# End of attention in a two-stream transformer layer: shifted halves copied by ScalarE, last division ahead of the inverse root, bias addition behind the norm

**Profile.** One profiled execution on the slowest core, in us unless ns is written; L12 is line 12 of the kernel. 1 busy time (PEld: TensorE's weight loads), 2 busy tenths in 40 slices (PEclk: granted clock), 3 DMA queues, 4 the chain that ended last, 5 costly groups with the idle time before them and its releaser, 6 DMA issues.

```text
span 2055.8 us, 34331 instructions
## 1 busy us (share of the span) xinstructions
PE 1649.6 (80%) x10467; PEld 1322.5 (64%) x10467; DVE 1290.6 (63%) x3558; ACT 893.4 (43%) x2340; POOL 809.6 (39%) x715
## 2 busy tenths in 40 slices
PE   7598237766268889889898988889798898989888
PEld 3488235544246668668666866766686686668667
DVE  7378467611267765865775685577658657756855
ACT  2444003021155733743482473257337434824732
POOL 5167310067347521630551263055216305512630
PEclk9765557888689999999999999989999999999999
DMA  5434420064462001000000100400010000001001
GB/s 164 115 121 129 134 84 1 1 155 70 115 204 67 22 21 43 22 11 32 23 22 22 43 22 11 139 12 22 21 43 22 11 32 23 22 21 43 22 11 52
DMA packets 108292, 110.59 MB, mean 54 GB/s; under 512 B 16668, under 2 KB 103440, under 8 KB 108080
## 3 DMA queue, kind: packets, MB, share of 16 engines
q1 hardware_dynamic: 74992, 74.17, 11.9%
q10 hardware_dynamic: 26944, 25.32, 3.7%
q0 software_dynamic: 6144, 8.52, 2.5%
HBM read 68.92 MB, written 39.08 MB: 53 GB/s over the span
## 4 chain that ended last, share of the span: by engine, by line
PE 48%; DVE 11%; issue 6%; ACT 4%; SPq 0%; DMA 0%; ACTq 0%; DVEq 0%; POOL 0%; POOLq 0%
PE layer_bank L124 10%; PE layer_bank L125 10%; PE layer_bank L126 10%; PE layer_bank L2152 4%; PE layer_bank L2139 4%; PE layer_bank L2125 4%; ACT layer_scores L1973 3%; PE layer_bank L2048 2%; DVE layer_o L1795 1%; DVE layer_o L1796 1%; PE layer_bank L2032 1%; PE layer_bank L2066 1%; DVE layer_ss L1757 1%; DVE layer_scores L1725 1%; PE layer_bank L2076 1%
## 5 line engine op out<-in xcount | busy, mean ns | idle before, releaser
L1658 POOL TENSOR_TENSOR layer_along_t<-layer_along_t,layer_scores 128x1024 f32<-128x1024 f32 x64 | 174.0, 2720 | 344.0 <-DVE layer_scores L1726 339.0
L1973 ACT ACTIVATE layer_scores<-layer_scores,layer_nmax 128x256 f32<-128x256 f32 (+1 forms) x512 | 240.2, 475 | 63.0 <-DVE layer_nmax L1822 63.0
L1822 DVE CUSTOM_DVE_ANT_0 layer_scores<-layer_bank,layer_mask 128x256 f32<-128x256 f32 (+1 forms) x512 | 169.1, 386 | 50.4 <-PE layer_bank L2125 45.2
L124 PE MATMUL layer_bank<-layer_wqkv_high,layer_hT 128*128 128x512 f32 x384 | 159.0, 414 | 33.9 <-DVE layer_wqkv_low_r L1711 23.9
L2139 PE MATMUL layer_bank<-keep_ident,layer_scores 128*128 128x128 f32 x896 | 134.9, 292 | 50.8 <-DVE layer_o L1796 24.0
L2004 ACT ACTIVATE layer_scores<-layer_bank,layer_b_g 128x512 f32<-128x512 f32 x96 | 66.0, 688 | 245.9 <-PE layer_bank L126 245.9
L2139 PEld LDWEIGHTS layer_bank<-keep_ident,layer_scores 128*128 128x128 f32 x896 | 100.9, 146 | 94.6 <-issue 35.1
L1677 POOL TENSOR_TENSOR layer_scores<-layer_scores,layer_rden 128x256 f32<-128x256 f32 (+1 forms) x128 | 103.2, 828 | 133.3 <-DVE layer_rden L1769 133.3
L125 PE MATMUL layer_bank<-layer_wqkv_low_r,layer_hT 128*128 128x512 f32 x384 | 153.9, 401 | 0.0
L126 PE MATMUL layer_bank<-layer_wqkv_high,layer_oT 128*128 128x512 f32 x384 | 153.6, 400 | 0.0
L124 PE MATMUL layer_bank<-layer_hT,layer_w_high 128*128 128x512 f32 (+1 forms) x352 | 140.2, 398 | 14.7 <-DVE layer_oT L1810 14.7
(11 more groups left out here) (333 smaller groups left out, 4408.9 us busy)
## 6 DMA issues: line engine op xcount, KB each, us to landing
layer_y<-y SPq DMA_DIRECT2D x18, 512.0 KB, 3.8
mlstm_m<-running_max SPq DMA_DIRECT2D x16, 512.0 KB, 6.7
layer_along_t<-x SPq DMA_DIRECT2D x16, 512.0 KB, 4.5
y<-layer_o ACTq DMA_DIRECT2D x16, 512.0 KB, 3.9
out<-layer_along_t ACTq DMA_DIRECT2D x16, 512.0 KB, 4.5
expert_rows<-router_row ACTq DMA_DIRECT2D x8, 528.0 KB, 4.6
first_ctx<-ctx SPq DMA_DIRECT2D x8, 512.0 KB, 8.8
nrm_x<-x SPq DMA_DIRECT2D x8, 512.0 KB, 9.0
```

Of the source, the lines that this page charges most:

```text
L124: nc.tensor.matmul(out, wh, dh, start=start, stop=False)
L1658: nc.gpsimd.tensor_tensor(T1[i][:], T1[i][:], T2[i], ALU.add).then_inc(*roped.up())
L1822: ins = nc.vector.tensor_tensor_reduce(SM[k % RB][:, c, own, :], psum[:, own, :], mask[:, own, :], -1.0, 3.0e38, ALU.add, ALU.min, nmax[k ...
L1973: ins = nc.scalar.activation(x, x, ACT.Exp, bias=nmax[k % RB][:, c:c + 1], scale=-1.0, accum_out=den[k % RB][:, c:c + 1])
```

**Timings so far.**

| what | value |
|---|---|
| time, median of 3 runs | 2052.1 us (2048.98 to 2053.27) |
| profiled execution | 2057.56 us, its span 2055.8 us |
| busy: TensorE, VectorE, ScalarE, GpSimd | 1649.6, 1290.6, 893.4, 809.6 us |
| TensorE idle at L2139 (transposes of the shares) until VectorE L1796 was done | 24.0 us, 8 times |
| TensorE idle at L2139 until GpSimd L1680 was done | 18.5 us |
| TensorE idle at L124 (first `w1` product) until VectorE L1810 was done | 14.7 us |
| VectorE L1795, normalising a half tile from SBUF | 64 times, 330/339/2312 ns (least, median, most) |
| VectorE L1796, the same from the bank `late` | 64 times, 395/402/542 ns |
| ScalarE copy of a whole bank, L1981, in the last pair | 0.60 us |

**Task.**

```python
def shift_token(t):                       # second half of the features comes from the token before
    t1, t2 = jnp.split(t, 2, axis=-1)
    t2 = jnp.pad(t2, ((0, 0), (1, 0), (0, 0)))[:, :-1]
    return jnp.concatenate([t1, t2], axis=-1)
...
o = local_attention(q, k, v)              # softmax(q k^T) in windows, times v
x = x + o @ wo
h = shift_token(x)
mu = h.mean(-1, keepdims=True)
var = h.var(-1, keepdims=True)
h = (h - mu) / jnp.sqrt(var + 1e-05) * lg + lb
h = h @ w1 + b1
a, g = jnp.split(h, 2, axis=-1)
h = a * jax.nn.gelu(g, approximate=False)
x = x + h @ w2 + b2
```

**Modification.** ScalarE copies the bank `late` to the second half of the tile `O` as soon as the statistics have read it, and that copy empties the bank. The normalisation then reads this half from `O` in SBUF and signals `rows_normed`. GpSimd does the last division (unit 15) before the inverse root of stream 0, not after it; for stream 1 it computes the inverse root ahead of the bias addition; and each bias addition waits for the normalisation of its stream. The high and low parts of stream 0's normalised rows are made one step k earlier in the lists of ScalarE and VectorE.

```diff
-    WO_AT, LATE_AT, NORM_AT, NT_AT, HIGH_AT, LOW_AT, RSTD_AT = 14, 15, 17, 18, 19, 20, 14
+    WO_AT, LATE_AT, NORM_AT, NT_AT, HIGH_AT, LOW_AT, RSTD_AT = 14, 15, 17, 18, 18, 19, U - 1
...
# sync: reload of Y
-                            hold(sp, K.sp_passed, *ring.moved(t, ("late", s)))
+                            hold(sp, K.sp_passed, *rows_normed.at(t, s + 1))
...
# gpsimd
                             nc.gpsimd.memset(plain(HH[s][:, MH - 1, :]), 0.0).then_inc(*cleared.up())
+                            if s:
+                                rstd_of(s)
+                            hold(pool, K.pool_passed, *rows_normed.at(t, s + 1))
                             nc.gpsimd.tensor_tensor(O[s][:, :, D:2 * D], Y[s][:], b2[:].unsqueeze(1).broadcast_to([P, NT, D]), ALU.add).then_inc(*yb2.up())
-                        rstd_of(1)
...
# vector
                         def normalize(s):
                             v.wait_ge(*rs.at(t, s + 1))
+                            v.wait_ge(*ring.moved(t, ("late", s)))
                             for i in range(NT):
                                 nc.vector.tensor_scalar(O[s][:, i, 0:P], Y[s][:, i, 0:P], stats[s][:, i, 0:1], rstd[s][:, i:i + 1], ALU.subtract, ALU.mult)
-                                ins = nc.vector.tensor_scalar(O[s][:, i, P:D], later(s)[:, i, :], stats[s][:, i, 0:1], rstd[s][:, i:i + 1], ALU.subtract, ALU.mult)
-                            ins.then_inc(*ring.out(("late", s)))
+                                ins = nc.vector.tensor_scalar(O[s][:, i, P:D], O[s][:, i, P:D], stats[s][:, i, 0:1], rstd[s][:, i:i + 1], ALU.subtract, ALU.mult)
+                            ins.then_inc(*rows_normed.up())
...
# scalar
+                        def keep_late(s):
+
+                            act.wait_ge(*step.at(t, (s + 1) * 2 * NT))
+                            nc.scalar.activation(O[s][:, :, P:D], ring.bank(("late", s))[:].rearrange("p (t d) -> p t d", t=NT), ACT.Copy).then_inc(*ring.out(("late", s)))
...
+                            if k == LATE_AT:
+                                keep_late(0)
                             if k == HIGH_AT:
                                 high_nT(0)
...
                             if n % MH:
                                 hidden_high(n - 1)
+                            if n == HIDDEN_PARTS[1][-1]:
+                                keep_late(1)
...
# tensor
                         def turn_normed(s):
-                            pe.wait_ge(*ring.moved(t, ("late", s)))
+                            pe.wait_ge(*rows_normed.at(t, s + 1))
```

More of the change, by code:

```diff
@@ L1432, in layer_phase @@
     TURN_AT = {1: len(TILE_UNITS) - 2, 2: len(TILE_UNITS) - 1}
-    WO_AT, LATE_AT, NORM_AT, NT_AT, HIGH_AT, LOW_AT, RSTD_AT = 14, 15, 17, 18, 19, 20, 14
+    U = len(ATTN_UNITS)
+    WO_AT, LATE_AT, NORM_AT, NT_AT, HIGH_AT, LOW_AT, RSTD_AT = 14, 15, 17, 18, 18, 19, U - 1
     HIDDEN_PARTS = (0,), (1,), (2, 3), (4, 5)
-    U = len(ATTN_UNITS)
     TLAG, DLAG, PLAG, VLAG, OLAG, RB, TR, TB = 2, 1, 3, 5, 6, 4, 3, 2
@@ L1551, in layer_phase @@
         q_ready, k_ready = Sig(R.sem("q_ready"), M8, M8), Sig(R.sem("k_ready"), M8)
-        smax = Sig(R.sem("scores_ready"), U)
         probs = Sig(R.sem("probs_ready"), U)
@@ L1558, in layer_phase @@
         rs = Sig(R.sem("rstd_ready"), STREAMS)
+        rows_normed = Sig(R.sem("rows_normed"), STREAMS)
         yb2 = Sig(R.sem("bias_added"), STREAMS)
@@ L1703, in _ @@
                 v.wait_ge(tgs, 1)
-                credit(v, q_ready, ring.emptied["late"], ring.emptied["heads"])
+                credit(v, q_ready, ring.emptied["heads"])
                 start_ring(v, ring.emptied["V"], ring.rank[("hT", 0, 0)] - 1, lambda: low_hT(-1))
@@ L1898, in _ @@
                         new_y(1, 1)
-                        for x in (ssum, clipped, rnorm, q_ready, rd, stat, step, fin, n_low, hid_low, ring.emptied["V"], ring.emptied["late"], ring.emptied["heads"]):
+                        for x in (rows_normed, ssum, clipped, rnorm, q_ready, rd, stat, step, fin, n_low, hid_low, ring.emptied["V"], ring.emptied["heads"]):
                             x.close()
@@ L1906, in _ @@
                 act.wait_ge(vones, 2 * STREAMS)
-                credit(act, ring.emptied["S"], *stored)
+                credit(act, ring.emptied["S"], ring.emptied["late"], *stored)
                 def high_hT(t):
@@ L2014, in _ @@
                             act.dma_start(ob[p * STREAMS + s], X3[s]).then_inc(stored[s].sem, 16)
-                        for x in (sq, root, probs, o_high, n_high, hid_high, tail_gelu, ring.emptied["S"]):
+                        for x in (ring.emptied["late"], sq, root, probs, o_high, n_high, hid_high, tail_gelu, ring.emptied["S"]):
                             x.close()
```

**After the run.** The kernel now needs 0.82% less time.

The changed kernel took 2036.43 us (median of 6 runs, 2032.44 to 2041.25), the kernel before 2052.77 us in the same comparison (6 runs, 2048.98 to 2058.81). The ratio is 0.9918, 95% interval 0.9897 to 0.9938. That is faster, by 16.3 us, and 2.4 us above the upper end of the predicted range.

The account below looks back on a forecast made before the run. Where the change acts, TensorE was taken as bound by the waits ending stream 0's attention. Saving 3.7 to 4.6 us per pair, 30 to 37 us in eight, with nothing from stream 1, gave 2020 us, range 2010 to 2034 us.

Parts of the forecast that it names:

- Stream 0, forecast 3.7 to 4.6 us per pair: End of stream 0's attention: division, inverse root and normalisation finish sooner, so `w1` starts near 1984 to 1985 instead of 1988.64.
- The collision: Stream 0's normalisation: two of eight instructions take 2.30 and 2.05 instead of 0.34 us beside GpSimd, 3.7 us lost.
- Stream 1 gives nothing: its transposes hardly wait.: Stream 1's normalisation and transposes: no gain claimed from the change, since TensorE hardly waits at those transposes.
- The gapless tail: TensorE behind stream 0's attention: nearly gapless, so the gain per pair carries through, 30 to 37 us in eight pairs.
- The rival, ScalarE's waiting: ScalarE's copies: its 2.9 us wait for statistics delays share and head copies in each pair; 2075 us, slower chance 0.03.
- the collisions merely move: Other half of the slower case: VectorE and GpSimd still collide, only elsewhere; with ScalarE's wait 2075 us, slower chance 0.03.
- The order of division and root: End of stream 0's attention: GpSimd's inverse root before the last division makes shares late; afterwards division ends near 1974.8, root 1976.2.
- The copy of stream 0's bank: ScalarE's 0.60 us copy empties `late` by 1973, so last shares' transposes and a product with v run during the normalisation.

**Why the prediction was right in direction and wrong in size.**

**The main cause.** The kernel became faster because, at the end of stream 0's attention, the bank with the shifted half is emptied early by ScalarE and VectorE's normalisation no longer runs beside a GpSimd instruction that holds it; the stretch from stream 0's statistics to its first `w1` product fell from 18.04 to 13.03 us in the last pair, some 39 us in eight pairs. Some 24 us were lost again behind it, mainly because the bias addition of stream 1, moved behind its normalisation, runs into a VectorE subtraction: the one that makes the low part of the hidden rows, for which the first `w2` product waits. It takes 2.53 instead of 0.68 us, once in every pair. With that one addition put back where it was, and everything else as changed, the kernel took 2021.53 us instead of 2036.43 us. (By the ratios to the kernel before the difference is 7 us, in the layer phase of the traces 12.5 us.)

**Stream 0, forecast 3.7 to 4.6 us per pair.** Right in its steps, and a little short: 5.01 us in the last pair, 4.91 us in the mean of eight. The forecast followed the chain of division, inverse root and normalisation and had the transposes of the normalised rows start 4.5 us earlier. They started 7.99 instead of 12.50 us behind the first statistics, 4.5 us earlier. (The normalisation took 2.1 us, not the 2.4 us of the forecast.) From there to `w1` up to 0.8 us was to be lost again, but this way became 0.5 us shorter: the prediction did not count that the granted clock over the stretch would be 1.00 instead of 0.81, which shows as 1.09 instead of 1.97 us for the same transposes.

**The collision.** Right in mechanism. Two of eight normalising instructions had taken 2.30 and 2.05 us while GpSimd divided and added; after the change none does, and with only stream 0's addition released early one takes 2.48 us again in the last pair, and the kernel 2050.81 us. The Trainium skill, "SBUF — State Buffer", section "Who interferes with whom", says that VectorE and GpSimd share one pair of ports to SBUF as an exclusive lock, which VectorE instructions in a two-port mode need, and also those with two inputs in SBUF while GpSimd reads SBUF. The traces agree with that rule, though they do not name the mode of an instruction: held were the normalisation from SBUF (2.48 us instead of 0.34) and the subtraction of two SBUF tiles (2.53 us instead of 0.68), while a copy and two affine steps reading a bank took 0.68 and 1.52 us beside a bias addition, no longer than elsewhere.

**"Stream 1 gives nothing: its transposes hardly wait."** This is the step that failed: the sum held stream 1 at nothing, and it lost 2.6 us per pair. It priced stream 1 by TensorE's wait at one place and did not ask which VectorE instructions the moved addition would meet. In the kernel before the addition ran ahead of stream 1's statistics, with VectorE idle for most of it. Moved, it meets the subtraction that the first `w2` product waits for. That wait grew from 2.29 to 3.80 us, and the products behind it ran at a granted clock of 0.50 instead of 0.62 in their first 4 us: 1.5 and 1.1 us, 2.6 us in the last pair, 21 us if each of the eight loses that.

**The gapless tail.** The sum carried stream 0's whole gain through to the end, 30 to 37 us, on the ground that TensorE has hardly an idle moment behind it. That held for most of `w1`, but the first `w2` product hangs on VectorE: in the kernel before it already waited 2.29 us in each pair, 18.3 us in all. There most of what was lost again was lost.

**The rival, ScalarE's waiting.** The prediction held that ScalarE's wait for the statistics would mostly be hidden (forecast 2.3 us in stream 0 and 0.2 us in stream 1; in the trace ScalarE idled 2.22 and 3.45 us ahead of the two copies). Right: without the copy of stream 1 the kernel took 2040.42 us, no faster than with it, and stream 0's stretch became shorter with its copy. The other half of that rival, that the collisions merely move, came true in part: stream 0's are gone, and stream 1, which had none, got one.

**The order of division and root.** The prediction named it as one of two things that stretch the chain. With the old order put back alone the kernel took 2042.18 us, its interval of the ratio (0.9901 to 0.9954) largely that of the change (0.9897 to 0.9938). The stretch from statistics to `w1` lasted 12.88 to 14.3 us, in the mean of the eight pairs 13.65 instead of 13.04 us, longer where the clock fell behind TensorE's wait for the division. That the order gives anything is not shown. The copy of stream 0's bank, which the prediction mentioned only in passing, mattered most: with stream 0's shifted half read from its bank and all else as changed the kernel took 2057.97 us.

**What stays open.** The single effects add up to the change only roughly, and TensorE's clock falls in other places in each kernel. Behind the same 2.28 us of idle time the clock fell in the first `w1` products in some pairs (0.83) and not in others (1.00): in one of eight in the changed kernel, in five with stream 1's addition put back; why was not settled. The earlier high and low parts of stream 0 were not undone by themselves. The wait of the first `w1` product for the low part rose from 14.7 to 18.2 us in eight pairs, so TensorE's wait shows no gain from it.

**What to carry to other kernels.**

When a GpSimd instruction is moved out of the way of one VectorE stage, write down what VectorE does in its new place, instruction by instruction, with the memory each operand comes from. Here the normalising step from SBUF and the subtraction of two SBUF tiles were held until the GpSimd instruction ended; instructions that read a PSUM bank were not, nor was every one that reads SBUF alone: a reduction of one SBUF tile (128x1024) took 1.21 us beside GpSimd additions of 2.72 us and ended 1.1 us ahead of them, 49 times. The moved addition cost some 7 to 15 us in stream 1, while the same move in stream 0 was worth 14.4 us. A bank that sits at a fixed place in a ring is worth a copy on an idle engine when TensorE's next group needs it before its slow reader is done.

**What was not expected of the hardware.**

A plain subtraction of two SBUF tiles was held as long as the normalising instructions were: 2.53 us beside a GpSimd addition of 2.38 us.

Behind a longer wait more products ran at the lower clock. A wait of 3.80 us was followed by 27 `w2` products at half speed (a start every 0.21 us, then every 0.12 us), one of 2.29 us, in the kernel before, by six at full speed and 16 such. In the eight pairs the granted clock of the first 4 us of `w2` was 0.57 to 1.00 before and 0.50 in seven of the eight after. In the kernel with the inverse root first, five `w1` products ran at full speed behind a wait of 2.28 us before the clock fell, from 1973.9 to 1977.3 us.
